# A two-layer transformer kernel on one NeuronCore: stacks of the small heads filled to 128 rows, and a filler product with each head's maxima

**Profiler page.** How to read it: one execution, slowest core, us unless ns; L and a number is a source line. 1 busy time by engine, 2 the same in 40 slices (tenths; PEclk the granted TensorE clock), 3 DMA queues, 4 the chain that set the end, 5 groups by cost and what they waited for, 6 DMA issues and landing times. The chain is left out here.

```text
span 4682.1 us, 82305 instructions
## 1 busy us (share of the span) xinstructions
PE 3766.3 (80%) x20833; PEld 2213.4 (47%) x20833; DVE 2934.0 (63%) x8376; ACT 2448.2 (52%) x7044; POOL 834.8 (18%) x968
## 2 busy tenths in 40 slices
PE   4788888888878878888787888888788887887876
PEld 3444444445444444444454454454444444444543
DVE  3666666565665666666656666666666666666665
ACT  2545546455554645546455464555545555464553
POOL 0212212021120211202112021211202112021120
PEclk9889989898898989989899898988989989898987
DMA  2010000101001010000100001000010100001001
GB/s 72 1 44 5 23 25 2 45 4 33 15 5 42 4 43 5 22 24 4 44 5 22 26 2 44 5 23 25 2 45 4 44 5 22 24 4 44 3 14 32
DMA packets 120031, 100.15 MB, mean 21 GB/s; under 512 B 13730, under 2 KB 109324, under 8 KB 119436
## 3 DMA queue, kind: packets, MB, share of 16 engines
q1 hardware_dynamic: 119532, 94.26, 7.0%
HBM read 51.50 MB, written 41.94 MB: 20 GB/s over the span
## 5 line engine op out<-in xcount | busy, mean ns | idle before, releaser
L1048 ACT ACTIVATE probs<-banks,negmax 128x128 f32<-128x128 f32 (+1 forms) x1536 | 626.0, 428 | 334.3 <-DVE negmax L1237 333.0
L1062 ACT ACTIVATE probsT<-banks 128x384 f32<-128x384 f32 (+1 forms) x1056 | 506.5, 526 | 438.3 <-PE banks L856 237.3
L754 POOL TENSOR_TENSOR probsT<-rz,one_col 128x256 f32<-128x256 f32 x384 | 233.8, 614 | 1902.6 <-DVE rz L1243 1902.6
L1236 DVE TENSOR_REDUCE negmax<-banks 128x1 f32<-128x128 f32 x768 | 218.7, 285 | 501.1 <-PE banks L844 496.6
L856 PE MATMUL banks<-ident,probs 128*128 128x128 f32 x2304 | 366.6, 295 | 167.7 <-DVE qk_sin L1247 115.3
L717 POOL TENSOR_TENSOR qk_cos<-qk_cos,qk_sin 128x512 f32<-128x512 f32 x256 | 324.9, 1269 | 933.3 <-DVE qk_sin L1344 933.3
L892 PE MATMUL banks<-wqkv_b,shifted 128*128 128x512 f32 x768 | 409.8, 650 | 64.8 <-DVE shifted L1325 61.8
L1213 DVE TENSOR_REDUCE neg_c<-banks 128x2 f32<-128x512 f32 x512 | 339.1, 684 | 110.1 <-PE banks L792 103.3
L856 PEld LDWEIGHTS banks<-ident,probs 128*128 128x128 f32 x2304 | 267.1, 148 | 279.9 <-issue 177.3
L844 PE MATMUL banks<-kT,qT 64*128 64x128 f32 (+1 forms) x3072 | 380.8, 369 | 0.0
L869 PE MATMUL banks<-probsT,v_ab 128*64 128x256 f32 (+1 forms) x3072 | 360.0, 358 | 0.0
(11 more groups left out here) (172 smaller groups left out, 7075.3 us busy)
## 6 DMA issues: line engine op xcount, KB each, us to landing
bounce<-probs SPq DMA_DIRECT2D x192, 192.0 KB, 2.8
k_heads<-bounce SPq DMA_DIRECT2D x128, 288.0 KB
x_in<-in_x SPq DMA_DIRECT2D x32, 128.0 KB, 2.1
out_x<-x_out SPq DMA_DIRECT2D x32, 128.0 KB, 1.9
wqkv_b<-in_wqkv_b SPq DMA_DIRECT2D x1, 1536.0 KB
k_heads<-in_c_rows SPq DMA_DIRECT2D x32, 48.0 KB
k_heads<-neg_rows SPq DMA_DIRECT2D x64, 12.0 KB
wqkv_a<-in_wqkv_a SPq DMA_DIRECT2D x1, 768.0 KB
```

The costliest lines, as they stand in the source:

```text
L754: g.tensor_tensor(spread_rz(L).rearrange("p t (a d) -> p t a d", d=DH), both, one_col[:].unsqueeze(2).unsqueeze(3).broadcast_to([P, NT, 2, ...
L1048: last = f(pair_probs[L][:, b, cols], ps(L, f"S{p}.{a}")[:, cols], ACT.Exp, bias=negmax[L][:, b, t:t + 1], accum_out=z[L][:, b, t:t + 1])
L1062: f(dst, src, func).then_inc(sem_taken(L, name), 1)
L1236: v.tensor_reduce(negmax[L][:, b, 0:1], both[:, a, 0:P], AX_X, ALU.max, negate=True)
```

**Old kernel.**

| | before |
|---|---|
| median of 3 executions | 4683.96 us (4673.24 to 4689.88) |
| profiled execution, its own time | 4683.94 us |
| span in the profile | 4682.1 us |
| TensorE products busy | 3766.3 us (80%) |
| TensorE weight loads busy | 2213.4 us (47%) |
| VectorE busy | 2934.0 us (63%) |
| ScalarE busy | 2448.2 us (52%) |
| GpSimd busy | 834.8 us (18%) |
| granted TensorE clock, mean | 0.89 |
| DMA | 100.15 MB, mean 21 GB/s |

**Task.**

```python
# _L1_attn_ref, D_HEAD = 8, N_HEADS = 16, L = 256
q = _apply_rope((x @ W_q.T).reshape(B, L, N_HEADS, D_HEAD), sin, cos)
k = _apply_rope((x @ W_k.T).reshape(B, L, N_HEADS, D_HEAD), sin, cos)
v = (x @ W_v.T).reshape(B, L, N_HEADS, D_HEAD)
scores = jnp.einsum('blhd,bshd->bhls', q, k) / math.sqrt(D_HEAD)
weights = jax.nn.softmax(scores, axis=-1)
out = jnp.einsum('bhls,bshd->blhd', weights, v).reshape(B, L, D_MODEL)
return out @ W_o.T
```

**Modification.** The stacks get all 128 rows: the 72 rows of data come first, then the three rows of ones and maxima, then 53 rows of zeros, and every product with a stack contracts over 128 rows. The constants (56 rows of 16 KB now, ahead 3 rows) are fetched in a step of their own after the last product of B1's feed-forward, "C.rows", no longer with the other pieces of the stack. Ahead of the two products of each head's maxima, TensorE computes one of 256 columns from constants (identity times mask) into the bank C.O, which the values overwrite later; so the wait for that bank comes before the first maximum. All merge lists are new.

```diff
--- before.py
+++ after.py
@@ -23,8 +23,10 @@
 CGROUP = 8
 CGROUPS = CHEADS // CGROUP
 CPAIRS = CHEADS // 2
+C_FILL = 256
 CROWS = 3
-CSTACK = CROWS + 9 * CDH
+C_DATA = 9 * CDH
+CSTACK = C_DATA + CROWS
 CSLOT = 16
 C_BESIDE = 12
 C_PARTS = [(2, 0, 0), (2, 1, 0), (4, 0, 1), (5, 0, 2), (4, 1, 1), (5, 1, 2)]
@@ -168,7 +170,7 @@
 BEFORE_A = [("x_in",)] + norm_phases(0) + [("A.qk", n) for n in range(4)] + [("v", "A", t) for t in range(NT)]
 BEFORE_B0 = out_phases("A") + norm_phases(1) + rotary_phases(0)
 BEFORE_B1 = out_phases("B0") + geglu_phases(0) + rotary_phases(1)
-BEFORE_C = (out_phases("B1") + geglu_phases(1) + [("x_of_B",)] + norm_phases(4)
+BEFORE_C = (out_phases("B1") + geglu_phases(1) + [("x_of_B",), ("C.rows",)] + norm_phases(4)
             + [("C.qk",), ("C.v",), ("C.split",)] + [("C.stack", n) for n in range(len(C_PARTS) + CGROUPS)])
 
 AFTER_C = [("C.tok",), ("C.norm",), ("C.out",)] + norm_phases(5) + [("D.h",)] + [("D.quant", 0, k) for k in range(4)]
@@ -256,74 +258,73 @@
 TURNS = {
     "sync": {
...
-        "loop": "60 66 6 25 24 2 44 4 15 6 2 9 6 46 48 47",
+        "loop": "61 3 16 7 13 24 2 53 49 7 2 4 15 59 48 49",
...
@@ -653,13 +654,12 @@
                 sp.wait_ge(*is_filled(L, i, "x"))
                 sp.dma_start(x_in[L][:], a["x"][bass.ds(LANES * i + LANES + L, 1)].rearrange(
                     "o (t p) e -> p (o t) e", p=P)).then_inc(x_loaded[L], 16)
+            elif phase == "C.rows":
+                sp.wait_ge(*is_taken(L, i, "B1.y"))
+                sp.dma_start(k_heads[L][C_DATA:P].rearrange("p a n -> p (a n)"), a["c_rows"]).then_inc(s_stack[0][L], 16)
             elif phase == "C.stack":
                 sp.wait_ge(s_ksplit[L], 5 * i + 1)
                 n, = args
-                if n == 0:
-                    sp.wait_ge(s_ksplit[L], 5 * i + 1)
-                    sp.dma_start(k_heads[L][0:CROWS].rearrange("p a n -> p (a n)"), a["c_rows"]).then_inc(
-                        s_stack[0][L], 16)
                 if n < len(C_PARTS):
                     done, w, m = C_PARTS[n]
                     sp.wait_ge((s_qsplit, s_ksplit)[w][L], 5 * i + done)
@@ -672,7 +672,7 @@
                 g = n - len(C_PARTS)
                 heads = slice(CGROUP * g, CGROUP * (g + 1))
                 for w in range(2):
-                    sp.dma_start(stacks[L][CROWS:CSTACK, w, heads, :], bounce[L][w].rearrange(
+                    sp.dma_start(stacks[L][0:C_DATA, w, heads, :], bounce[L][w].rearrange(
                         "a b (d h) n -> (a b d) h n", h=CHEADS)[:, heads, :]).then_inc(s_stack[g][L], 16)
             elif phase == "x_out":
                 sp.wait_ge(*is_taken(L, i, "out"))
@@ -682,7 +682,7 @@
         def core_step(L, i, core, part, n):
             if part == "rows":
                 sp.wait_ge(*is_taken(L, i, f"CN{n}"))
-                sp.dma_start(stacks[L][0:CROWS, 0, CGROUP * n:CGROUP * (n + 1), :], neg_rows[L][:, n, :]).then_inc(
+                sp.dma_start(stacks[L][C_DATA:CSTACK, 0, CGROUP * n:CGROUP * (n + 1), :], neg_rows[L][:, n, :]).then_inc(
                     s_rows[n][L], 16)
 
         def pair_step(L, i, core, part, p):
@@ -780,13 +780,16 @@
         pe.wait_ge(ready_act, SETUP_ACT)
 
         def core_step(L, i, core, part, n):
-            q, k = stacks[L][0:CSTACK, 0], stacks[L][0:CSTACK, 1]
+            q, k = stacks[L][:, 0], stacks[L][:, 1]
             if part == "max":
 
                 name, h = f"CS{n}", C_ORDER[n]
                 if n % CGROUP == 0:
                     g = n // CGROUP
                     pe.wait_ge(s_stack[g][L], 16 * STACK_DMAS[g] * (i + 1))
+                if n == 0:
+                    pe.wait_ge(*is_free(L, i, "C.O"))
+                mm(ps(L, "C.O")[:, 0:C_FILL], ident_bf[:], mask_bf[:, 0, 0:C_FILL], start=True, stop=True)
                 pe.wait_ge(*is_free(L, i, name))
                 for t in range(NT):
                     last = mm(ps(L, name)[:, t * T:(t + 1) * T], q[:, h, t * P:(t + 1) * P], k[:, h, :],
@@ -813,7 +816,6 @@
 
                 if n == 0:
                     pe.wait_ge(*is_taken(L, i, "C.v"))
-                    pe.wait_ge(*is_free(L, i, "C.O"))
                 for at in (2 * n, 2 * n + 1):
                     pe.wait_ge(*is_taken(L, i, f"CT{at}"))
                 for s in range(NT):
@@ -1507,8 +1509,9 @@
     sinc = np.repeat((np.stack([-np.sin(ang), np.sin(ang)], -1).reshape(T, CDH)).T, CHEADS, 0)
     s = f(CDH ** -0.5)
     c["c_rope"] = np.stack([cosc * s, sinc * s, cosc, sinc]).astype(f)
-    ones = np.full((CROWS, CHEADS * T // 2), 0x3F803F80, np.uint32).view(f)
-    c["c_rows"] = np.concatenate([np.zeros_like(ones), ones], 1)
+    rows = np.zeros((P - C_DATA, 2, CHEADS * T // 2), np.uint32)
+    rows[:CROWS, 1] = 0x3F803F80
+    c["c_rows"] = rows.view(f).reshape(P - C_DATA, CHEADS * T)
     return c
```

More of the change, by code:

```diff
@@ L258 @@
         "start": (
-            "0 1 1 1 1 1 1 1 2 1 2 1 2 1 4 3 1 3 2 1 2 1 2 1 2 1 4 1 5 2 1 1 1 2 1 2 3 1 1 2 3 1 2 1 17 1 1 2 6 1 "
-            "2"
+            "0 2 5 1 7 3 1 2 5 1 2 1 1 1 3 2 1 1 1 1 2 1 6 2 1 1 3 1 1 1 1 1 1 1 2 2 1 1 1 1 7 1 7 1 1 2 6 1 1 1 "
+            "1 1 1"
         ),
-        "loop": "60 66 6 25 24 2 44 4 15 6 2 9 6 46 48 47",
+        "loop": "61 3 16 7 13 24 2 53 49 7 2 4 15 59 48 49",
         "end": (
[4 rows of a table removed]
[4 rows of a table added]
         ),
@@ L270 @@
     "tensor": {
-        "start": "0 1 1 1 2 1 1 4 1 2 2 1 1 3 1 3 9 3 3 1 3 1 1 2 3 2 4 1 1 1 1 1 1 1 3 2 11 1 9 1 9 1 2",
+        "start": "1 1 5 4 2 1 1 3 1 1 1 1 1 7 6 1 2 1 1 1 1 4 1 1 2 2 3 2 1 1 2 1 2 1 6 1 30",
         "loop": (
[5 rows of a table removed]
[4 rows of a table added]
         ),
         "end": (
[4 rows of a table removed]
[4 rows of a table added]
         ),
@@ L286 @@
     "scalar": {
-        "start": "2 4 1 1 2 1 1 1 1 2 1 1 2 2 1 2 1 1 6 4 4 1 3 1 1 2 3 2 3 1 4 3 5 1 4 1 8 1 9 1 5 1 2",
+        "start": "3 4 2 1 2 1 1 1 3 2 1 4 1 1 2 3 1 1 2 1 3 6 1 1 2 1 3 2 2 1 3 2 2 1 9 1 26",
         "loop": (
[4 rows of a table removed]
[4 rows of a table added]
         ),
         "end": (
[4 rows of a table removed]
[4 rows of a table added]
         ),
@@ L301 @@
     "vector": {
-        "start": "0 1 2 2 2 5 1 2 3 2 3 1 6 1 2 1 1 1 1 1 1 4 1 1 2 1 1 1 2 1 5 1 1 2 1 1 4 1 2 1 15 1 2 1 9 1 2",
+        "start": "2 2 1 2 1 1 2 3 2 4 1 2 4 2 2 2 1 1 3 3 2 2 1 1 1 1 1 1 1 1 1 1 1 1 4 1 2 1 1 1 21 1 14",
         "loop": (
[4 rows of a table removed]
[4 rows of a table added]
         ),
         "end": (
[4 rows of a table removed]
[4 rows of a table added]
         ),
@@ L316 @@
     "gpsimd": {
-        "start": "2 1 3 1 2 1 3 2 4 1 1 2 1 4 2 2 3 2 3 1 2 1 1 2 1 1 2 4 3 1 5 1 2 1 5 2 7 1 5 1 10 1 1 1 1",
+        "start": "0 1 2 3 1 2 1 1 1 1 4 1 2 1 5 4 1 1 1 2 1 1 1 2 2 1 1 4 1 2 1 2 4 1 3 1 9 1 1 1 11 1 16",
         "loop": (
-            "6 11 1 1 4 4 1 2 2 1 1 3 4 3 9 4 3 2 3 3 23 23 3 10 25 2 16 3 12 1 11 30 35 1 3 26 3 27 3 16 10 4 1 "
-            "4 2 10 1 4 3 1 4 2 5 1 3 2 3 2 3 1 2 1"
+            "8 9 2 2 1 1 2 6 1 1 3 6 7 3 4 1 1 2 2 2 6 1 22 14 1 9 57 1 4 15 4 85 35 2 4 1 5 10 10 6 1 2 6 2 9 12 "
+            "3 3 3 4 3 5 2 1"
         ),
         "end": (
[4 rows of a table removed]
[4 rows of a table added]
         ),
```

**Outcome.** New time over old: 1.0163, so slower.

| | before | after |
|---|---|---|
| median | 4686.26 us (4 runs) | 4759.51 us (4 runs, 4754.65 to 4766.82) |
| ratio to before, 95% interval | | 1.0163 [1.0138, 1.0187] |
| span in the profile | 4682.1 us | 4755.0 us |
| TensorE products busy | 3766.3 us | 3694.7 us |
| TensorE's waits ahead of products, all releasers summed | 895.3 us | 1044.0 us |

From the page after the change: busy us of each engine, and TensorE's granted clock in 40 slices of the span, in tenths.

A forecast was written before the change was run, and what follows sets the result against it. At the maxima TensorE was taken to wait mostly for VectorE's reduction, with VectorE the next limit. From 4686.26 us, 64 us saved less about 28 us for fillers, net about 36 us, gave 4648 us, between 4570 and 4745 us.

The forecast's parts named there:

- the bound on the lists: Whole kernel: the new order of turns can shift either side by half a per cent and can't be costed.
- The larger fetch: Constants grow from 3 to 56 rows of 16 KB, 0.9 MB per batch, fetched earlier; nothing was counted for it.
- The half clock: Around a lane's sixteen head maxima: granted clock averages 0.57 over 28 us, about 24 us at half clock.
- the 24 us of half clock per loop: Around the maxima: fillers lift the clock in most of it, saving at most 4 us per loop, 64 us over sixteen.
- 28 us for the fillers: Before the maxima: 512 fillers cost 56 us at full clock, half hidden in waits for VectorE, about 28 us paid.
- they cost no columns: Products with the stacks: the wider contraction over 128 rows costs no columns; no gain was credited to it.
- The rival named: At the maxima: clock stays at half, fillers cost 0.29 us each, a third paid: about 4733 us; slower had chance 0.27.

**Why the prediction was wrong.**

The prediction was a gain of 36 us, to 4648 us, and the kernel lost 73 us, to 4759.5 us, above the range of 4570 to 4745 us.

**The main cause: the new merge lists.** The kernel before with nothing but the new lists takes 4825.1 us, 1.0293 [1.0269, 1.0318] of before. The whole change with the old lists takes 4634.8 us, 0.9894 [0.9878, 0.9911]. Two runs, each leaving out one side, so show a loss of 2.9% from the lists and a gain of 1.1% from the rest. In microseconds, the lists alone cost 138, and rows and fillers on top of them gave 66 back, which leaves the 73 that were lost.

**The step that failed: the bound on the lists.** The prediction said that the new order could shift the time by half a per cent to either side and couldn't be costed. It shifted it by 2.9%, six times the bound, and to the slower side. The bound had no row behind it. TensorE's products filled 80% of the span before and its waits ahead of them 895 us; with the lists alone these waits became 1061 us, and the products took 17.5 us less.

**How the lists cost it.** Two of TensorE's waits make up the growth. With the lists alone its wait for GpSimd's scaling of the rotated heads went from 8.0 to 114.2 us and its wait for the stacks of core C from 31.9 to 95.8 us. The first of them is read here from the lists and the traces. The order of the steps in TensorE's own program, for one lane's rotary stage of layer 0 (lane 0) and what the list puts between its steps (lane 1):

```
old: 0 rnorm | 1 A turn 0 | 0 rot 0 | 1 A scores 1 | 0 rot 1 | 1 A values 0 | 0 rot 2, rot 3, turn 0 to 3 | 1 A turn 1
new: 0 rnorm | 1 D.quant 7 | 1 v of A | 0 rot 0 to 3 | 1 D.quant 8 | 0 turn 0 to 3 | 1 D.hT
```

"rnorm", "rot" and "D.quant" hold no work for TensorE, and "turn" transposes the rotated heads that VectorE and GpSimd made. In the old order TensorE does products of the other lane's core A while they are made. In the new one the other lane is in its 4-bit quantization, which is VectorE's work, and TensorE has only the products of v. Stretches of 5 us in the changed kernel (start:end, length, then busy us of TensorE, its weight loads, VectorE, ScalarE and GpSimd, granted clock, DMA share, GB/s):

```profile
985.00:990.00 5.00, 4.32 (x10) 1.74 (x10) 4.97 (x10) 1.79 (x3) 1.21 (x1) 1.00 0.00 0
990.00:995.00 5.00, 3.13 (x9) 1.81 (x8) 5.00 (x11) 1.68 (x3) 2.60 (x3) 0.85 0.00 0
995.00:1000.00 5.00, 2.77 (x5) 0.89 (x3) 4.75 (x11) 1.04 (x3) 2.76 (x3) 0.81 0.00 0
```

VectorE is busy for 4.75 to 5.00 us of each 5 and TensorE for 2.77 in the last, at the end of which it waits:

```profile
1000.11 3.74 PE L888 MATMUL banks<-ident,qk_cos 128*128 128x128 f32 x16 [2.34 <-POOL qk_cos L727]
```

In the kernel before, the same 16 products follow the other core's products with no wait for GpSimd, and TensorE is busy for 4.89 us of 5, at a granted clock of 0.66 (first the stretch, then the timeline):

```profile
979.00:984.00 5.00, 4.89 (x31) 2.94 (x30) 4.14 (x13) 3.77 (x14) 3.10 (x3) 0.66 0.01 2
```

```profile
981.27 1.55 PE L869 MATMUL banks<-probsT,v_ab 128*64 128x256 f32 x8
982.75 2.05 PE L886 MATMUL banks<-ident,qk_cos 128*128 128x128 f32 x16
```

Lane 1 waits in its rotary stage of layer 0 as well. Products of the other lane, which stood between and behind the turns, now come ahead of them (12 in one go). TensorE after the change:

```profile
1059.16 5.69 PE L894 MATMUL banks<-wqkv_b,shifted 128*128 128x512 f32 x12 [0.42 <-DVE shifted L1327]
1066.88 1.09 PE L888 MATMUL banks<-ident,qk_cos 128*128 128x128 f32 x8 [2.03 <-POOL qk_cos L727]
1068.33 1.76 PE L888 MATMUL banks<-ident,qk_cos 128*128 128x128 f32 x8 [0.36 <-POOL qk_cos L727]
```

and before it:

```profile
1037.56 1.04 PE L886 MATMUL banks<-ident,qk_cos 128*128 128x128 f32 x8
1038.43 1.02 PE L892 MATMUL banks<-wqkv_b,shifted 128*128 128x512 f32 x2
1039.29 1.04 PE L886 MATMUL banks<-ident,qk_cos 128*128 128x128 f32 x8
```

The third place is lane 1's layer 1. In the new order its products are split in two by the norm of lane 0. The first half comes behind waits of 3.24 us for xT (lane 0's input of core C, which VectorE writes) and 1.55 us for GpSimd, the norm's products behind 0.65 us, and the second half behind none; the timeline of TensorE after the change:

```profile
842.21 0.43 PE L888 MATMUL banks<-ident,xT 128*128 128x128 f32 x2 [3.24 <-DVE xT L1398]
844.19 1.97 PE L888 MATMUL banks<-ident,qk_cos 128*128 128x128 f32 x8 [1.55 <-POOL qk_cos L727]
846.81 0.69 PE L888 MATMUL banks<-ident,normed 128*128 128x128 f32 x2 [0.65 <-DVE normed L1291]
847.28 1.91 PE L888 MATMUL banks<-ident,qk_cos 128*128 128x128 f32 x8
```

and before it, where all sixteen follow one wait for xT of 1.87 us:

```profile
816.61 0.69 PE L886 MATMUL banks<-ident,xT 128*128 128x128 f32 x2 [1.87 <-DVE xT L1396]
817.08 3.62 PE L886 MATMUL banks<-ident,qk_cos 128*128 128x128 f32 x16
```

So TensorE now has little or nothing beside the rotations. By the timeline of the changed kernel, lane 0's layer 0 makes up about 48 us of the 111.5 us, lane 1's layer 0 about 36 us and lane 1's layer 1 about 21 us. Shortening GpSimd's part of the rotation in the changed kernel, so that it scales two heads of eight, gave back 71 us, which shows that the stage is on the path there. It doesn't show how much of the lists' loss goes through it: VectorE's products became shorter too, TensorE's wait for GpSimd fell by 31 us only (to 80.2 us), and the same edit wasn't run with the old lists. The second wait that grew, for the stacks of core C (31.9 to 78.1 us in the changed kernel, in both lanes instead of one), wasn't tried by itself. The larger fetch of constants isn't its cause, as it is 95.8 us with the lists alone and the small fetch. Which of the five engines' lists matters most can't be said either, as they weren't tried one by one.

**The half clock was rightly seen as a thing to win.** The prediction had the fillers lift the clock in the 24 us of half clock per loop, which lie in the 28 us around one lane's sixteen maxima. The granted clock of these 28 us went from 0.57 to 0.88 (0.61 to 0.85 over all rounds), and its mean over the kernel from 0.890 to 0.934. The sum forecast for it, 64 us less 28 us for the fillers, was 36 us; with the old lists rows and fillers together gave 52 us. That the two are near each other is partly luck, as the forecast was made of fillers alone, and these gave nothing by themselves. The Trainium skill, in "TensorE: Matmul & The Clock Gate", section "What's actually happening", says that the clock gate follows how busy the array has recently been. By that rule, more work in the idle gaps raises the clock, and the trace agrees for the fillers (0.57 to 0.70 with them alone). For the 128 rows it can't be read from the busy time in the profile, which fell (20.36 to 19.04 us of 28) while the clock rose from 0.57 to 0.70.

**But the gain isn't the fillers' alone.** The prediction credited the fillers alone and said of the 128 rows only that they cost no columns. They showed no such cost, and the step misses their effect. Under the old lists fillers alone measured 1.001 [0.9998, 1.0021] and rows alone 0.9973 [0.9954, 0.9991]; both together 0.9894. So fillers were worth 46 us where the rows were there, and nothing where they weren't. Under the new lists the rows took off 49 us and the fillers on top of them 17 us.

**The rival named was the wrong one.** The way to a slower kernel was said to be a clock that stays at half, with 4733 us. The clock rose, and the kernel was slower for another reason.

**The larger fetch.** The prediction counted nothing for the 0.9 MB of constants per sequence. No run has this fetch without the 128 rows, so it has no price of its own; rows and fetch together took 7 us off with the old lists and 49 us with the new ones. The fetch of the next x, which follows it in the queue, lands after 7.0 us where it was 2.1 us; no run shows this to cost time.

**What to carry to other kernels.**

When a change comes with a new order of instructions, the order is a change of its own, and the first run should split the two: the old order with the new work, and the new order with the old work. Where two streams share in-order engines, look at what stands beside each stage that one engine limits; in this kernel rotary stages with little of TensorE's work beside them left it waiting 111 us for their last step instead of 8. A better average (here the granted clock, 0.89 to 0.93) says nothing on the time while the waits aren't added up beside it.

**What the runs showed of the hardware.**

- Products of the same 256 columns over 128 rows in place of 75, the 53 added rows being zeros, went with a higher granted clock: 0.70 in the stretch of the maxima, where it was 0.57, although TensorE was busy for less of it (19.04 us of 28, 20.36 before). Over all sixteen rounds the clock of this stretch averages 0.74, where it was 0.61; with the new order, 0.67 where it was 0.58. These kernels also differ by the larger and earlier fetch of constants, the place of the rows of ones and an earlier wait for a PSUM bank, and no run has the width alone.
- Time doesn't follow the mean clock step by step: with the old lists a mean of 0.905 (fillers alone) gave 4689.4 us, 0.902 (rows alone) 4680.9 us and 0.922 (both) 4634.8 us, and with the new lists 0.934 gave 4759.5 us.
- A product of two SBUF tensors on VectorE took 954 ns on average beside GpSimd's full rotations and 727 ns beside the shortened ones. The Trainium skill, in "GPSIMD Engine Reference", section "1. Specifications", states that GpSimd shares its interfaces to SBUF with VectorE and that they contend when VectorE has two SBUF inputs. By that rule VectorE's products slow down beside GpSimd's, and the two runs agree: the shortest of these products took 678 ns in both, the longest 1565 ns with the full rotations and 922 ns with the short ones.
